# The q projection split over two later steps, its squares summed on another engine, and a second output projection one step later

## The chip, the cores and the metric

The kernel runs on the 8 cores of one Trainium2 chip. Each core handles one half (512 rows) of one of four batches; the cores don't talk to each other. The metric is the device time of the slowest core, in microseconds. The engines are called PE (matrix multiply), DVE (VectorE), ACT (ScalarE), POOL (GpSimd) and SP (the engine that issues most of the DMAs).

## The reference

The input is x of shape (4, 1024, 256), float32. The reference computes an attention layer and a gated feed-forward layer, each followed by a residual sum and a layer norm. What matters here is the attention, with 16 query heads of width 128 and one shared key and value head:

```
xn = layernorm(x, g_norm)
q = xn @ Wq                      # 16 heads x 128
k, v = split(xn @ Wkv)           # one head
q, k = l2norm(16 q) * 4, l2norm(k) * 4
out = softmax(q k^T) v           # for each head, over 1024 keys
x = layernorm(x + layernorm(out @ Wout, g_out))
x = layernorm(x + ffn(x))        # int8 weights with scales, silu(gate) * up, down
```

## The kernel before

Matrix products are made in float32 precision by splitting each operand into a high and a low part of a faster type; each product is then three passes (`PASSES`): low x high, high x low, high x high. ACT writes the high part, DVE computes the low part as a difference.

The heads are handled in eight pairs (`PAIRS`). A pair has eight steps, four for each head (`UH`). A unit is the work of a step: two blocks of 128 keys against 512 queries, so a tile of 128x1024. In step s of pair k each engine has a written order of work, and the engines meet only through semaphores:

- PE: scores of the unit two ahead (`scores(n + AHEAD)`, into one of two tiles ps_s), then the product of the current unit's probabilities with v (`second(n)`, into ps_out). At step 0 it first projects q of the next pair (`q_project`, 24 matmuls into ps_aux). At step 1 come the denominators of the previous pair, at steps 2 and 3 (`AT_Y`) the output projections of its two heads (`project`, 12 matmuls each), all three into ps_aux as well.
- ACT: for each unit two exponentials of the scores, p and p_hi (`exps`, L504 and L505). Besides, it makes high parts (wq_hi, wo_hi, oT_hi, qT_hi), evacuates q with a square and a copy of 1024 columns (`q_evac`), and multiplies q by its inverse norms in eight 128x128 instructions (`q_scale`, four for each head, at steps 1 and 2). In pairs 1 to 3 it also casts weights of the later layer, at steps 6 and 7 (`cast`).
- DVE: for each unit p_lo (`p_split`, L688), and the running sum over units, sum_a, with a fold into p_sum for each head (steps 1 and 5). Besides: the sum of q's squares at step 0 (`q_norm_sum`, L660), a transposition of q in blocks (`q_turn`), low parts, the inverses of the denominators at step 1, and the addition of a head's projected output to acc_y (`y_add`, four instructions, L751, at steps 2 and 4, `AT_Y_ADD`).
- POOL: the power -1/2 for the norms of q (`q_rsqrt`), and the split of p_sum into two parts.
- SP: the DMA of turned q from q_turns to qT32 (`q_move`) and the loads of the weights, in a fixed order.

ps_aux is one tile with several uses. A projection of an output waits until DVE has added the one before it (`y_added`); the projection of q waits for the same semaphore, for the additions of the pair before. Scores wait until ACT has finished the exponentials of the unit two before; `second` waits for p_lo of its unit; q32 is reused when both heads of the pair before were turned. Pair 0 has no output projections. The q of pairs 1 to 6 is transposed by DVE and DMA, that of pairs 0 and 7 by PE. In pair 5 the denominators of its own first head come at step 5 and their projection at step 6. After pair 5 follows an order written out by hand for the last heads, which begins with `q_project(7)`, and then the feed-forward layer.

Of the kernel before, what the change touches and what calls it, by code (L numbers as in the profile page):

```python
# [7 lines left out]
def bass_mqa_postln_swiglu_core(nc, x, g_norm, w_q, w_kv, w_out, g_out,  # L8
# [13 lines left out]
    OWN = out.shape[0]  # L22
    DH = w_kv.shape[1] // 2
# [7 lines left out]
    PAIRS = H // 2  # L31
# [25 lines left out]

    AT_Q, AT_DEN, AT_Y, AT_Y_ADD, AT_LAST_DEN, AT_LAST_Y = 0, 1, (2, 3), (2, 4), 5, 6
    AT_SCALE, AT_TURN, AT_MOVED, AT_QT = (1, 2), (1, 2), (4, 6), (4, 7)

# [5 lines left out]
    with ExitStack() as top:  # L66
# [281 lines left out]
        def _(pool):  # L348
# [23 lines left out]
            def q_rsqrt(k, hd=1):  # L372
                pool.wait_ge(q_sum, q_step(k, hd))
                n = NT if k else HT
                nc.gpsimd.tensor_tensor(q_sums(sumsq_eps, k, hd), q_sums(sumsq, k, hd), q_eps[:, 0:n], ALU.add).then_inc(q_eps_added, 1)
                pool.wait_ge(q_eps_added, q_step(k, hd))
                nc.gpsimd.tensor_tensor(q_sums(rnorm, k, hd), q_sums(sumsq_eps, k, hd), half_neg[:, 0:n], ALU.pow).then_inc(q_rnorm, 1)

# [45 lines left out]
        def _(act):  # L424
            def wq_split(k):

                act.wait_ge(wq_loaded[k % 2], 16 * (k // 2 + 1))
                if k >= 2:
                    act.wait_ge(q_mm, k - 1)
                act.activation(wq[k % 2][0][:, :, :], wq_raw[k % 2][:, :, :], ACT.Copy).then_inc(wq_hi, 1)  # L430
# [29 lines left out]
            def kt_evac(i, ps):  # L460
                act.wait_ge(kt_mm, i + 1)
                act.activation(kT[0][:, keys(i)], ps, ACT.Copy).then_inc(kt_hi, 1)

            def q_evac(k, ps):
                act.wait_ge(q_mm, k + 1)
                if k >= 2:
                    act.wait_ge(q_turned, 2 * (k - 1))
                for hd in range(1 if k else 2):
                    act.activation(q_units(q_sq, k, hd), q_units(ps, k, hd), ACT.Square).then_inc(q_squared, 1)  # L469
                if by_pe(k):  # L470
                    act.activation(q32[:, :].rearrange("p (u a j) -> p u a j", a=B, j=QUADS),
                                   ps[:, :].rearrange("p (u j a) -> p u a j", a=B, j=QUADS), ACT.Copy).then_inc(q_copied, 1)
                else:
                    act.activation(q32[:, :], ps[:, :], ACT.Copy).then_inc(q_copied, 1)

            def q_scale(k, hd):
                act.wait_ge(q_rnorm, q_step(k))
                act.wait_ge(q_copied, k + 1)
# [55 lines left out]
            for k in range(PAIRS - 2):  # L534
                for s in range(STEPS):
                    n = STEPS * k + s + AHEAD
                    if s == 0 and k >= 1:
                        out_split(2 * k - 1)
                    if s == 0 and k + 2 < PAIRS:
                        wq_split(k + 2)  # L540
                    if s == UH:
                        out_split(2 * k)
                    if s == AT_Q:
                        q_evac(k + 1, ps_aux)
                    if s == AT_MOVED[0]:
                        qt_moved_evac(k + 1, 0)
                    exps(n)
                    if s in AT_SCALE:
                        q_scale(k + 1, AT_SCALE.index(s))
# [51 lines left out]
        def _(dve):  # L601
# [70 lines left out]
            def q_norm(k, hd=1):  # L672

                dve.wait_ge(q_rnorm, q_step(k, hd))
                dve.wait_ge(q_copied, k + 1)
                n = NT if k else HT
# [129 lines left out]
            for k in range(PAIRS - 2):  # L806
                for s in range(STEPS):
                    n = STEPS * k + s + AHEAD
                    if s == 0:
                        if k >= 1:  # L810
                            out_split(2 * k - 1)
                        q_norm_sum(k + 1)
                    if s == AT_DEN and k >= 1:
# [11 lines left out]
                    p_split(n)  # L825
                    if s in AT_TURN:
                        q_turn(k + 1, AT_TURN.index(s))
                    if s == AT_LAST_DEN and k == LAST_PAIR:
# [80 lines left out]
            out_split(2 * k - 1)  # L909
            q_norm_sum(k + 1)  # L910
            p_split(n + 2)
# [142 lines left out]
        def _(pe):  # L1054
# [24 lines left out]

            def q_project(k, ps):  # L1080
                pe.wait_ge(wq_lo, k + 1)
                for t in range(HT):
# [6 lines left out]
                ins.then_inc(q_mm, 1)  # L1089

# [102 lines left out]
            for k in range(PAIRS - 2):  # L1193
                for s in range(STEPS):
                    n = STEPS * k + s
                    if s == AT_Q:
                        if k >= 1:
                            pe.wait_ge(y_added, 2 * k - 2)
                        else:
                            pe.wait_ge(k_normed, 3)  # L1200
                            pe.wait_ge(v_lo, 2)
                        q_project(k + 1, ps_aux)
                    scores(n + AHEAD)
                    if s == AT_DEN and k >= 1:
                        pe.wait_ge(q_copied, k + 2)
                        pair_denominators(k - 1)
# [57 lines left out]
            scores(n + 3)  # L1264
            pe.wait_ge(q_copied, k + 2)
            denominators(2 * k - 1)
# [108 lines left out]
```

## Time and profile before

| | |
|---|---|
| median of 3 runs | 296.43 us (295.9 to 296.48) |
| the profiled execution | 296.45 us |
| its span on the slowest core | 294.6 us (all cores 292.9 to 294.6) |
| busy, PE / DVE / ACT / POOL | 272.1 / 270.2 / 201.9 / 52.4 us |
| granted TensorE clock | 0.989 to 0.998 of full speed on all cores |

The span reaches from the first to the last instruction of the slowest core. A row of a timeline gives the start of an instruction, how long it took, its engine and line, and what it writes and reads; a bracket at the end tells how long the engine had been idle and whose end released it. Consecutive instructions of an engine overlap a little, so the cost of one in a full queue is the distance between starts.

### The profile page before, as it was taken

To read this page: it belongs to the slowest core of one execution; us is meant where nothing else is said; L and a number is where in the kernel's file an instruction comes from. 1 tells how busy PE (TensorE), PEld (TensorE's weight loads), DVE (VectorE), ACT (ScalarE), POOL (GpSimd) and SP (SyncE) were. 2 spreads that over 40 slices of the span, in tenths; PEclk is the share of its full clock that TensorE was granted. 3 is DMA by queue.
4 is the path that set the end of the run, shared out by engine and by line. 5 is a ranking of instruction groups with operands and counts; after the bars stand their busy time and mean duration, and the time that the engine had idled before them with its cause. 6 is when DMAs were issued, how large, how long until landed. Compare 5 with 4: busy or idle time off the path is not lost.

```text
span 294.6 us, 4532 instructions; the slowest of 8 cores (292.9 to 294.6 us)
## 1 busy us (share of the span) xinstructions
PE 272.1 (92%) x1595; PEld 236.2 (80%) x1595; DVE 270.2 (92%) x433; ACT 201.9 (69%) x299; POOL 52.4 (18%) x97
## 2 busy tenths in 40 slices
PE   7689999997999799979997999799999999899991
PEld 5678887786888688868886888687899999799891
DVE  5798998989998999899989998999899999999794
ACT  1486989694899489947995779675748663515560
POOL 3272210220022002200220022001203010402022
PEclk9999999999999999999999999999999999999999
DMA  5672211202020112011111110110000000000011
GB/s 148 164 137 54 71 38 37 71 0 53 21 66 8 46 27 65 11 37 34 38 35 36 37 27 12 36 36 3 0 2 0 2 1 2 0 0 2 0 39 36
DMA packets 16935, 10.53 MB, mean 36 GB/s; under 512 B 4624, under 2 KB 16400, under 8 KB 16912
## 3 DMA queue, kind: packets, MB, share of 16 engines
q1 hardware_dynamic: 16640, 10.24, 13.9%
q8 instruction: 13, 0.21, 0.3%
q14 instruction: 10, 0.08, 0.1%
q10 hardware_dynamic: 272, 0.00, 0.1%
HBM read 6.56 MB, written 0.52 MB: 24 GB/s over the span
## 4 chain that ended last, share of the span: by engine, by line
PE 31%; DVE 30%; issue 16%; ACT 15%; DMA 4%; POOL 1%; SPq 1%; DVEq 0%; POOLq 0%; ACTq 0%
PE ps_out L1137 9%; PE ps_s L1113 8%; DVE sum_a L699 6%; DVE p_lo L688 5%; ACT p_hi L505 4%; DVE acc_y L751 4%; ACT p L504 4%; PE ps_aux L1162 4%; PE ps_s L1234 3%; PE ps_aux L1087 3%; DMA wq_raw<-in_L_attn_Wq_dram 2%; DVE sum_b L900 2%; ACT q_sq L469 2%; DVE q_turns L666 1%; DMA qT<-q_turns 1%
## 5 line engine op out<-in xcount | busy, mean ns | idle before, releaser
L688 DVE TENSOR_TENSOR p_lo<-p,p_hi 128x1024 fp32r<-128x1024 f32 x60 | 72.8, 1214 | 8.9 <-ACT p_hi L505 8.9
L504 ACT ACTIVATE p<-ps_s 128x1024 f32<-128x1024 f32 x60 | 61.8, 1030 | 25.2 <-PE ps_s L1113 25.0
L505 ACT ACTIVATE p_hi<-ps_s 128x1024 fp32r<-128x1024 f32 x60 | 61.7, 1029 | 0.0
L1113 PE MATMUL ps_s<-qT_lo,kT_hi 128*128 128x512 f32 (+1 forms) x152 | 54.8, 360 | 0.4 <-ACT p_hi L505 0.4
L1113 PE MATMUL ps_s<-qT_hi,kT_lo 128*128 128x512 f32 (+1 forms) x152 | 54.4, 358 | 0.0
L1113 PE MATMUL ps_s<-qT_hi,kT_hi 128*128 128x512 f32 (+1 forms) x152 | 54.3, 358 | 0.0
L1137 PE MATMUL ps_out<-p_hi,v_lo 128*128 128x512 f32 (+1 forms) x136 | 50.8, 374 | 0.0
L1137 PE MATMUL ps_out<-p_lo,v_hi 128*128 128x512 f32 (+1 forms) x136 | 50.1, 369 | 0.0
L1137 PE MATMUL ps_out<-p_hi,v_hi 128*128 128x512 f32 (+1 forms) x136 | 49.9, 367 | 0.0
L388 POOL CAST p_sum_hl<-p_sum 128x32 fp32r<-128x32 f32 x19 | 9.0, 474 | 154.4 <-DVE p_sum L705 154.4
L1113 PEld LDWEIGHTS ps_s<-qT_lo,kT_hi 128*128 128x128 f32 x152 | 28.7, 189 | 5.7 <-issue 0.8
L1113 PEld LDWEIGHTS ps_s<-qT_hi,kT_hi 128*128 128x128 f32 x152 | 28.6, 188 | 4.4
L1113 PEld LDWEIGHTS ps_s<-qT_hi,kT_lo 128*128 128x128 f32 x152 | 28.7, 189 | 4.3
L699 DVE TENSOR_TENSOR sum_a<-sum_a,p 128x1024 f32<-128x1024 f32 x26 | 31.5, 1210 | 0.0
L1137 PEld LDWEIGHTS ps_out<-p_lo,v_hi 128*128 128x128 f32 x136 | 25.5, 188 | 4.6
L1137 PEld LDWEIGHTS ps_out<-p_hi,v_hi 128*128 128x128 f32 x136 | 25.6, 188 | 3.7
L1137 PEld LDWEIGHTS ps_out<-p_hi,v_lo 128*128 128x128 f32 x136 | 25.6, 188 | 3.7
L1162 PE MATMUL ps_aux<-wo_lo,oT_hi 128*128 128x256 f32 x62 | 18.1, 292 | 8.8 <-DVE acc_y L751 6.6
L751 DVE SCALAR_TENSOR_TENSOR acc_y<-ps_aux,rden,acc_y 128x256 f32<-128x256 f32 x58 | 24.0, 472 | 0.0
L511 ACT ACTIVATE oT_hi<-ps_out 128x512 fp32r<-128x512 f32 (+1 forms) x19 | 10.2, 538 | 18.5 <-PE ps_out L1137 14.9
L1162 PEld LDWEIGHTS ps_aux<-wo_lo,oT_hi 128*128 128x128 f32 x62 | 11.7, 189 | 11.6 <-DVE acc_y L751 8.3
L1162 PE MATMUL ps_aux<-wo_hi,oT_hi 128*128 128x256 f32 x62 | 17.3, 279 | 0.0
(180 smaller groups left out, 581.3 us busy)
## 6 DMA issues: line engine op xcount, KB each, us to landing
qT<-q_turns SPq DMA_DIRECT2D x48, 64.0 KB, 2.1
wq_raw<-in_L_attn_Wq_dram SPq DMA_DIRECT2D x8, 256.0 KB, 4.3
wo_raw<-in_L_attn_Wout_dram SPq DMA_DIRECT2D x8, 256.0 KB, 3.0
x_own<-in_L_attn_x_dram SPq DMA_DIRECT2D x2, 256.0 KB, 3.3
x_other<-in_L_attn_x_dram SPq DMA_DIRECT2D x2, 256.0 KB, 5.4
out_dram<-y SPq DMA_DIRECT2D x4, 128.0 KB, 1.8
wkv_raw<-in_L_attn_Wkv_dram SPq DMA_DIRECT2D x1, 256.0 KB, 7.2
wi_gate<-in_L_ffn_w_gate_dram SPq DMA_DIRECT2D x1, 256.0 KB, 5.8
```

The lines of the kernel that those rows point to most:

```text
L388: nc.gpsimd.tensor_copy(p_sum_hl[:, e % 2, 0, :], p_sum[e % 2][:, :]).then_inc(p_sum_hi, 1)
L504: act.activation(p32[n % NB][:, :], ps_s[n % 2][:, :], ACT.Exp, scale=SCALE)
L505: act.activation(p_hi[n % NB][:, :], ps_s[n % 2][:, :], ACT.Exp, scale=SCALE).then_inc(p_done, 1)
L511: act.activation(oT[e % 2][0][:, columns(e)], ps_out[:, bank(e)], ACT.Copy).then_inc(ot_hi, 1)
L688: nc.vector.tensor_tensor(p_lo[n % NB][:, :], p32[n % NB][:, :], p_hi[n % NB][:, :], ALU.subtract).then_inc(p_lo_done, 1)
L699: nc.vector.tensor_tensor(sum_a[:, :], sum_a[:, :], p32[j][:, :], ALU.add).then_inc(a_done, 1)
L751: return nc.vector.scalar_tensor_tensor(out=acc_y[:, t, :], in0=ps, scalar=r, in1=acc_y[:, t, :], op0=ALU.mult, op1=ALU.add)
L1087: ins = pe.matmul(ps[:, t * 2 * DH:(t + 1) * 2 * DH], xnT[a][:, c, t * P:(t + 1) * P], wq[k % 2][w][:, c, :], start=(c == 0 and m == 0), s ...
L1113: ins = pe.matmul(ps_s[n % 2][:, j * (W // per):(j + 1) * (W // per)], kT[a][:, (j0 + j) * P:(j0 + j + 1) * P], qT[k % 2][w][:, hd, q], st ...
L1137: ins = pe.matmul(ps_out[:, q], v[a][:, t, :], (p_hi, p_lo)[w][n % NB][:, j * (W // per):(j + 1) * (W // per)], start=(t == 0 and m == 0), ...
L1162: ins = pe.matmul(y_ps(e)[:, i * D:(i + 1) * D], oT[e % 2][a][:, t * P:(t + 1) * P], wo[k % 2][w][:, hd, :], start=(m == 0), stop=(m == 2))
L1234: ins = pe.matmul(gate_up_ps(u, m), wg[m][:, c, o * P:(o + 1) * P], x2T[a][:, c, g * HQ:(g + 1) * HQ], start=(c == 0 and a == 1), stop=(c ...
```

## The change

The second output projection of a pair goes from step 3 to step 4, and its addition from step 4 to step 5. The projection of q for pairs 2 to 6 goes from step 0 of the pair before to steps 6 and 7 of the pair before that, in two parts of 12 matmuls. ACT copies each part to q32 and then squares it out of q32 in four 128x128 instructions that also sum (`accum_out`); the square of 1024 columns and the sum on DVE go. For pairs 1 and 7 the projection stays where it was, but its squares are summed by eight such instructions. The two scalings and turns of q are at steps 0 and 1 rather than 1 and 2 (in pair 0 as before), and wq_lo is made at step 3 rather than 5. Several semaphores count by two because q comes in two parts.

```
-    AT_Q, AT_DEN, AT_Y, AT_Y_ADD, ... = 0, 1, (2, 3), (2, 4), 5, 6
-    AT_SCALE, AT_TURN, AT_MOVED, AT_QT = (1, 2), (1, 2), (4, 6), (4, 7)
+    AT_Q, AT_DEN, AT_Y, AT_Y_ADD, ... = 0, 1, (2, 4), (2, 5), 5, 6
+    AT_Q_PARTS, AT_WQ = (6, 7), 3
+    AT_MOVED, AT_QT = (4, 6), (4, 7)
...
+        def scale_step(k, hd):
+            return hd + (1 if k == 1 else 0)
+        def in_parts(k):
+            return 2 <= k <= PAIRS - 2
...
+            def q_square_sums(k, parts):
+                act.wait_ge(q_copied, q_step(k, parts[-1]))
+                if k >= 2:
+                    act.wait_ge(q_rnorm, q_step(k - 1))
+                for u in range(parts[0] * HT, (parts[-1] + 1) * HT):
+                    ins = act.activation(q_sq[:, u * DH:(u + 1) * DH], q32[:, u * DH:(u + 1) * DH], ACT.Square, accum_out=sumsq[:, u:u + 1])
+                ins.then_inc(q_sum, len(parts))
...
+            def q_evac_part(k, i, ps):
+                act.wait_ge(q_mm, q_step(k, i))
+                act.wait_ge(q_turned, 2 * (k - 1))
+                part_of = slice(i * OWN, (i + 1) * OWN)
+                act.activation(q32[:, part_of], ps[:, part_of], ACT.Copy).then_inc(q_copied, 1)
+                q_square_sums(k, (i,))
...
     # ACT, step s of pair k
-                    if s == AT_Q:
+                    if s == AT_Q and k == 0:
                         q_evac(k + 1, ps_aux)
+                    if s in AT_Q_PARTS and in_parts(k + 2):
+                        q_evac_part(k + 2, AT_Q_PARTS.index(s), ps_aux)
                     ...
                     exps(n)
...
     # DVE, step s of pair k
-                        q_norm_sum(k + 1)
...
+                    if s == AT_WQ and k + 2 < PAIRS:
+                        wq_split(k + 2)
...
     # PE, step s of pair k
-                    if s == AT_Q:
+                    if s == AT_Q and k == 0:
+                        pe.wait_ge(k_normed, 3)
+                        pe.wait_ge(v_lo, 2)
+                        q_project(k + 1, ps_aux)
+                    if s in AT_Q_PARTS and in_parts(k + 2):
                         if k >= 1:
-                            pe.wait_ge(y_added, 2 * k - 2)
+                            pe.wait_ge(y_added, 2 * k)
                         else:
-                            pe.wait_ge(k_normed, 3)
-                            pe.wait_ge(v_lo, 2)
-                        q_project(k + 1, ps_aux)
+                            pe.wait_ge(q_copied, 4)
+                        q_project(k + 2, ps_aux, (AT_Q_PARTS.index(s),))
                     scores(n + AHEAD)
```

## Rows read from the trace of the kernel before

**Rows 1.** Part 1 of the page, busy time: us, share of the span, instructions.

```profile
PE 272.1 (92%) x1595; PEld 236.2 (80%) x1595; DVE 270.2 (92%) x433; ACT 201.9 (69%) x299; POOL 52.4 (18%) x97
```

**Rows 2.** Groups by cost: busy us, mean ns of one, then idle time before them.

```profile
L1162 PE MATMUL ps_aux<-wo_lo,oT_hi 128*128 128x256 f32 x62 | 18.1, 292 | 8.8 <-DVE acc_y L751 6.6 <-DVE acc_y L750 1.6 <-DVE den_own L734 0.6
```

**Rows 3.** Timeline of PE, pair 2 and the start of pair 3.

```profile
99.65 0.39 PE L1162 MATMUL ps_aux<-wo_lo,oT_hi 128*128 128x256 f32 x1 [1.66 <-DVE acc_y L751]
...
105.36 0.39 PE L1113 MATMUL ps_s<-qT_lo,kT_hi 128*128 128x512 f32 x1
...
108.12 0.39 PE L1113 MATMUL ps_s<-qT_lo,kT_hi 128*128 128x512 f32 x1
...
113.66 0.28 PE L1087 MATMUL ps_aux<-wq_lo,xnT_hi 128*128 128x256 f32 x1
...
116.52 0.40 PE L1113 MATMUL ps_s<-qT_lo,kT_hi 128*128 128x512 f32 x1
...
129.56 0.39 PE L1162 MATMUL ps_aux<-wo_lo,oT_hi 128*128 128x256 f32 x1 [1.66 <-DVE acc_y L751]
```

**Rows 4.** Timeline of DVE, the same stretch.

```profile
99.51 1.21 DVE L688 TENSOR_TENSOR p_lo<-p,p_hi 128x1024 fp32r<-128x1024 f32 x1
...
103.51 1.65 DVE L751 SCALAR_TENSOR_TENSOR acc_y<-ps_aux,rden,acc_y 128x256 f32<-128x256 f32 x4
...
105.08 0.68 DVE L744 TENSOR_TENSOR oT_lo<-ps_out,oT_hi 128x512 fp32r<-128x512 f32 x1
...
106.27 1.22 DVE L688 TENSOR_TENSOR p_lo<-p,p_hi 128x1024 fp32r<-128x1024 f32 x1
...
107.41 1.22 DVE L699 TENSOR_TENSOR sum_a<-sum_a,p 128x1024 f32<-128x1024 f32 x1
...
112.47 0.65 DVE L714 TENSOR_TENSOR wq_lo<-wq_raw,wq_hi 128x512 fp32r<-128x512 f32 x1
...
118.33 1.21 DVE L660 TENSOR_REDUCE sumsq<-q_sq 128x8 f32<-128x1024 f32 x1
...
120.57 1.23 DVE L688 TENSOR_TENSOR p_lo<-p,p_hi 128x1024 fp32r<-128x1024 f32 x1 [1.03 <-ACT p_hi L505]
...
124.87 0.70 DVE L666 STREAM_TRANSPOSE q_turns<-q 128x512 f32<-128x512 f32 x1
...
125.50 1.18 DVE L699 TENSOR_TENSOR sum_a<-sum_a,p 128x1024 f32<-128x1024 f32 x1
...
127.89 1.62 DVE L751 SCALAR_TENSOR_TENSOR acc_y<-ps_aux,rden,acc_y 128x256 f32<-128x256 f32 x4
```

**Rows 5.** Timeline of ACT, the same stretch.

```profile
106.93 1.03 ACT L504 ACTIVATE p<-ps_s 128x1024 f32<-128x1024 f32 x1 [0.83 <-PE ps_s L1113]
...
112.04 1.06 ACT L445 ACTIVATE w_up<-wi_up 128x1024 fp32r<-128x1024 int8 x1
...
115.75 0.61 ACT L511 ACTIVATE oT_hi<-ps_out 128x512 fp32r<-128x512 f32 x1
...
116.75 1.05 ACT L469 ACTIVATE q_sq<-ps_aux 128x1024 f32<-128x1024 f32 x1
...
118.56 1.07 ACT L504 ACTIVATE p<-ps_s 128x1024 f32<-128x1024 f32 x1
...
122.70 1.27 ACT L481 ACTIVATE q<-q,rnorm 128x128 f32<-128x128 f32 x4
```

**Rows 6.** Timeline of ACT, pair 0.

```profile
30.62 1.04 ACT L469 ACTIVATE q_sq<-ps_aux 128x1024 f32<-128x1024 f32 x1
...
44.70 0.63 ACT L486 ACTIVATE qT_hi<-qT 128x512 fp32r<-128x512 f32 x1 [1.83 <-DMA qT<-q_turns]
```

**Rows 7.** Timeline of DVE and PE, pair 5 and the start of the tail.

```profile
193.15 1.65 DVE L751 SCALAR_TENSOR_TENSOR acc_y<-ps_aux,rden,acc_y 128x256 f32<-128x256 f32 x4
...
205.66 0.28 PE L1087 MATMUL ps_aux<-wq_lo,xnT_hi 128*128 128x256 f32 x1
```

**Rows 8.** Busy time by stretch: its length, then PE, PEld, DVE, ACT, POOL.

```profile
206.00:236.00 30.00, 30.00 (x218) 27.96 (x216) 28.50 (x40) 20.50 (x26) 5.35 (x7) 1.00 0.00 1
```

More of the change, by code:

```diff
@@ L374, in q_rsqrt @@
                 n = NT if k else HT
-                nc.gpsimd.tensor_tensor(q_sums(sumsq_eps, k, hd), q_sums(sumsq, k, hd), q_eps[:, 0:n], ALU.add).then_inc(q_eps_added, 1)
+                nc.gpsimd.tensor_tensor(q_sums(sumsq_eps, k, hd), q_sums(sumsq, k, hd), q_eps[:, 0:n], ALU.add).then_inc(q_eps_added, 2 if k else 1)
                 pool.wait_ge(q_eps_added, q_step(k, hd))
-                nc.gpsimd.tensor_tensor(q_sums(rnorm, k, hd), q_sums(sumsq_eps, k, hd), half_neg[:, 0:n], ALU.pow).then_inc(q_rnorm, 1)
+                nc.gpsimd.tensor_tensor(q_sums(rnorm, k, hd), q_sums(sumsq_eps, k, hd), half_neg[:, 0:n], ALU.pow).then_inc(q_rnorm, 2 if k else 1)
             def wq_split(k):
@@ L428, in wq_split @@
                 if k >= 2:
-                    act.wait_ge(q_mm, k - 1)
+                    act.wait_ge(q_mm, 2 * (k - 1))
                 act.activation(wq[k % 2][0][:, :, :], wq_raw[k % 2][:, :, :], ACT.Copy).then_inc(wq_hi, 1)
@@ L462, in kt_evac @@
                 act.activation(kT[0][:, keys(i)], ps, ACT.Copy).then_inc(kt_hi, 1)
+            def q_square_sums(k, parts):
[5 more added lines that the diff above has]
+                ins.then_inc(q_sum, len(parts))
             def q_evac(k, ps):
-                act.wait_ge(q_mm, k + 1)
+                act.wait_ge(q_mm, 2 * (k + 1))
                 if k >= 2:
                     act.wait_ge(q_turned, 2 * (k - 1))
-                for hd in range(1 if k else 2):
-                    act.activation(q_units(q_sq, k, hd), q_units(ps, k, hd), ACT.Square).then_inc(q_squared, 1)
+                for hd in range(0 if k else 2):
+                    act.activation(q_units(q_sq, k, hd), q_units(ps, k, hd), ACT.Square).then_inc(q_squared, 2 if k else 1)
                 if by_pe(k):
                     act.activation(q32[:, :].rearrange("p (u a j) -> p u a j", a=B, j=QUADS),
-                                   ps[:, :].rearrange("p (u j a) -> p u a j", a=B, j=QUADS), ACT.Copy).then_inc(q_copied, 1)
+                                   ps[:, :].rearrange("p (u j a) -> p u a j", a=B, j=QUADS), ACT.Copy).then_inc(q_copied, 2)
                 else:
-                    act.activation(q32[:, :], ps[:, :], ACT.Copy).then_inc(q_copied, 1)
+                    act.activation(q32[:, :], ps[:, :], ACT.Copy).then_inc(q_copied, 2)
+                if k:
+                    q_square_sums(k, (0, 1))
+            def q_evac_part(k, i, ps):
[4 more added lines that the diff above has]
+                q_square_sums(k, (i,))
             def q_scale(k, hd):
                 act.wait_ge(q_rnorm, q_step(k))
-                act.wait_ge(q_copied, k + 1)
+                act.wait_ge(q_copied, 2 * (k + 1))
                 for t in range(HT):
@@ L547, in _ @@
                     exps(n)
-                    if s in AT_SCALE:
-                        q_scale(k + 1, AT_SCALE.index(s))
+                    for hd in range(2):
+                        if s == scale_step(k + 1, hd):
+                            q_scale(k + 1, hd)
                     if s == AT_MOVED[1]:
@@ L674, in q_norm @@
                 dve.wait_ge(q_rnorm, q_step(k, hd))
-                dve.wait_ge(q_copied, k + 1)
+                dve.wait_ge(q_copied, 2 * (k + 1))
                 n = NT if k else HT
@@ L825, in _ @@
                     p_split(n)
-                    if s in AT_TURN:
-                        q_turn(k + 1, AT_TURN.index(s))
+                    for hd in range(2):
+                        if s == scale_step(k + 1, hd):
+                            q_turn(k + 1, hd)
                     if s == AT_LAST_DEN and k == LAST_PAIR:
@@ L909, in _ @@
             out_split(2 * k - 1)
-            q_norm_sum(k + 1)
             p_split(n + 2)
@@ L1078, in k_transpose, with q_project @@
                 ins.then_inc(kt_mm, 1)
-            def q_project(k, ps):
+            def q_project(k, ps, parts=(0, 1)):
                 pe.wait_ge(wq_lo, k + 1)
-                for t in range(HT):
+                for t in range(parts[0] * PT, (parts[-1] + 1) * PT):
                     if k == 0 and t % PT == 0:
@@ L1088, in q_project @@
                                             wq[k % 2][w][:, c, :], start=(c == 0 and m == 0), stop=(c == C - 1 and m == 2))
-                ins.then_inc(q_mm, 1)
+                ins.then_inc(q_mm, len(parts))
             def q_transpose(k, hd, ps):
@@ L1264, in _ @@
             scores(n + 3)
-            pe.wait_ge(q_copied, k + 2)
+            pe.wait_ge(q_copied, 2 * (k + 2))
             denominators(2 * k - 1)
```

12 lines of the change are left out of this document (5 added, 7 removed).

## The prediction

> **What bounds the kernel now.** I read part 1 of the page first. The reader is to see that PE and DVE are both at 92% of the span and ACT at 69% [rows 1]: two engines are near the bound, so the order between them matters more than either sum. The groups by cost then say where PE stands still: of 8.8 us ahead of the output projections (L1162), 6.6 end with acc_y of L751 [rows 2]; the rest is the like wait of pair 1 (L750) and one on den_own in pair 5. In PE's timeline the wait is the one at step 3: the pair's second projection needs ps_aux, which the addition of the first still reads. PE idles 1.66 us before 99.65 and before 129.56 [rows 3], and so in each of the five pairs 1 to 5, about 8.2 us in all. A pair takes 129.56 - 99.65 = 29.9 us. PE's own work in it is 8 steps of 2.77 (105.36 to 108.12), 2.86 for q (113.66 to 116.52) and two projections of 1.4: 27.9.
>
> DVE is as full. From 118.33 it sums the squares (1.21 us) and then idles 1.03 for the exponentials of step 0 [rows 4]. So that sum is hidden today: without it DVE would wait longer for the same instruction. What fixes the pair is a loop: exponentials of step 0 (call their end, when the p_lo of step 0 may start, E0; here 120.57), DVE's order up to the first y addition, done at 129.51, then PE's second projection and the next steps.
>
> **The change part by part.** The time of a pair is again a loop, and I follow it from the new wait. PE now projects q two steps before the pair's end, and at step 6 waits for both y additions, because q goes into ps_aux too. The second addition has moved from DVE's step 4 to step 5, ahead of that step's p_lo. Call its end T.
>
> From E0 to T, on DVE alone. Up to the first addition the rows take 129.51 - 120.57 = 8.94 us; the second q_turns, now in step 1, adds 0.63 (124.87 to 125.50). From there to the old place of the second addition 99.51 to 103.51 is 4.00, less that turn: 3.37. Then come what the second addition is newly behind: wq_lo 0.57 (0.65 less an overlap; it moved from step 5 to 3), oT_lo and qT_lo 1.19 (105.08 to 106.27), p_lo 1.14 (106.27 to 107.41), sum_a 1.14, and the addition itself 1.65 (103.51) [rows 4]. With 0.1 because the first turn, now in step 0, waits for four scalings of 1.17 spaced on ACT against 1.14 of p_lo beside them, that is 18.7 us.
>
> From T to the next E0, on PE and ACT. PE alone: both parts of q, two steps, and the scores of step 0: 2.86 + 5.54 + 1.38 = 9.8. ACT starts 0.2 after the end of the scores (105.36 + 1.38 against 106.93) and an instruction of 1024 columns costs it 0.905 from start to start (two from 116.75 to 118.56) and 1.03 in full, so its two exponentials take 1.94 until p_lo may start, and 1.83 ahead of another instruction [rows 3, 5]. So the floor is 11.9, and a pair lasts at least 18.7 + 11.9 = 30.6, already above 29.9. In the trace of before step 6 begins at 108.12, 17.5 after its E0, where the new order can't begin it before 18.7.
>
> On ACT stand two parts of q ahead of the exponentials of steps 6 and 7. A part is a copy of 512 columns, 0.60 as oT_hi (115.75), 0.11 to be seen by its own engine (an estimate: the tail of an instruction and a semaphore), and four squares of 128 columns with a sum. The trace has no square with a sum. The bounds: a 128x128 scaling, the nearest row, takes (1.27 - 0.40)/3 = 0.29 from start to start (four in 1.27 at 122.70, mean 0.40 of one) [rows 5]; without a scale operand it might be 0.20; unoverlapped and with a read of the accumulator as long as half of it, 0.60. I take 0.35, the nearest row plus a little for that read. A part is then 0.71 + 1.40 = 2.11. The old square of 1024 columns (0.90 from start to start, 116.75) goes.
>
> ACT's chain after T: first part ready 1.43 + 0.2 = 1.63; part 2.11; exponentials 1.83; qT_hi 0.52; part 2.11; exponentials 1.83; oT_hi and wq_hi 1.00 (115.75 to 116.75); exponentials of step 0 1.94: E0 = T + 13.0. That exceeds the floor by 1.1. Pairs 1 to 3 have two weight casts of 0.95 (112.04) between, both in this chain: + 1.9 [rows 5]. So a loop takes 31.7, and 33.6 where the casts fall. In before these casts cost nothing, since the loop ended on PE's wait.
>
> For the squares, the Trainium skill (ScalarE: Activation LUTs, section "What ACT_TABLE_LOAD costs") gives for an ACTIVATE without pointer operands 186 ns plus 0.833 ns a column, with 93 ns of overlap with its neighbour; the 0.60 of a 512-column one agrees. By it a square would be 0.20 apart, the accumulator's read left aside, and the whole kernel would come to 306 instead of 315.
>
> Pair 0. Here the squares of pair 1 go to ACT as well: from 30.62 today a square and a copy, 1.81; then a copy 1.04, 0.10 and eight squares 2.80: 3.94, so everything behind on ACT is 2.13 later. ACT has no gap until it waits for the moved q at 44.70; that DMA hangs on the same scaling, so the gap isn't slack: 46.83 [rows 6]. From there: qT_hi 0.54, two exponentials 3.62, wo_hi 0.52, and the ACT chain from its first part (2.11 + 1.83 + 0.52 + 2.11 + 1.83 + 1.00 + 1.94): E0 = 62.85, T = 81.55 in pair 1. Then three loops with casts, 100.8: 182.35 in pair 4, and one of 31.7: the second addition of pair 5 ends at 214.05, against 193.15 + 1.65 = 194.8 now [rows 7]. In pair 5 PE meets this wait after the scores of step 5 (ahead of the denominators). Then: second product 1.4, scores 1.38, projection 1.45, three more pieces 4.2: q of pair 7 at 222.5, against 205.66: + 16.85.
>
> Tail. Eight squares replace a square and DVE's sum. q's sums are ready 3.94 + 3.06 = 7.0 after the projection starts, where now square, sum and waits take 5.5: 1.5 later. PE is busy 30.00 of 30.00 us behind [rows 8], so nothing takes it back; DVE has 1.5 idle there, so I keep 1.5, from 0.5 to 2.1.
>
> What is moved otherwise: the wq DMA is issued behind an earlier wq_lo, but in SP's queue it stands behind wo_load, which still waits for step 6; the q DMAs of the first head go a step sooner; POOL's pow stands between the sums of step 5 and those of step 1, both at least 3 us away. None of these is on the loop. PE's former wait at step 3 becomes one of about 1.3 at step 4, inside the time that PE has to spare.
>
> Sum: 294.6 + 16.85 + 1.5 = 312.95 span. The profiled execution took 296.45 us with its span of 294.6, so 1.85 lie around it: 314.8, which I round to 315.0. The median shown is 296.43, the same for this purpose.
>
> **The rivals.** (1) Cheap squares. At 0.29 each the sum is 0.06 x 65 = 3.9 less (each 0.1 us counts for 0.8 in five loops, 1.6 in pairs 0 and 1, and 0.9 in the tail): 311. At 0.20 it is about 306, and if ACT is never behind and the casts find a gap, every loop is at its floor of 30.6: about 300. For it: ACT is only 69% busy. Against: the squares sit in the stretch of the loop where PE and ACT alternate. (2) Dear squares, 0.50 to 0.60: 325 to 331. (3) The other side: y's second addition comes in time for step 6. Then the five waits of 1.66 go and nothing new comes: PE's 27.9 a pair sets the time, 296.45 - 8.2 + 1 for pair 0's ACT = 289. For it: 1.66 is PE's only gap in a pair, and DVE loses 1.2 of work. Any gain at all needs a T less than 18.0 after E0, even with ACT at its floor (29.9 - 11.9), and the whole of it one by 15.8 (17.5 less the wait of 1.66), so 2.9 us less of DVE than I count between the two. Against: the rows of DVE are the same instructions in the new order. (4) The new wait is just as long as the old one: within 0.2%. This is also where it would land if the parts of q filled PE's new wait.
>
> **How the numbers follow.** The forecast, squares between 0.29 and 0.47: 311 to 323, 0.60. Rival 1: 0.17 (300 to 311). Rival 2: 0.08. Rival 3: 0.11. Rival 4: 0.04. Range 302 to 325: it takes in nearly all of rival 1 and the edge of 2, and leaves 3, 4 and the dearest squares out. A measurement of this kernel tells about 0.2%, 0.6 us: faster 0.11, same 0.04, slower 0.85.
>
> **What would show it.** In the changed profile: PE's timeline with a gap of about 3 us ahead of the first q matmul of step 6, ended by acc_y; none or about 1 us at the second projection; DVE idle 4 to 5 us a pair, before the p_lo of steps 6 and 7; squares at 0.35 apart; pairs 1 to 3 about 2 us longer than the next. Wrong would be: no gap at step 6, or a pair under 29.9, or DVE without idle time.

## The result and the profile after

The changed kernel takes 320.36 us, the median of 4 runs (318.71 to 323.96), against 296.46 for the kernel before: a ratio of 1.077, 95% interval 1.073 to 1.081. In some executions of any of these kernels the cores of one die, or of both, have a lower granted clock and take longer, as here in the run of 323.96 (0.81 to 0.84): the ratios and all times from here on leave such runs out (the changed kernel then stands at 320.08), and where every run has them, the times of the die at full clock are compared. The profiled execution took 320.08 us and its span is 318.3. The forecast was 315.0, within 302 to 325, and slower.

Part 1 of the page of the changed kernel, busy time as in [rows 1]:

```profile
PE 283.7 (89%) x1595; PEld 244.7 (77%) x1595; DVE 262.2 (82%) x426; ACT 211.3 (66%) x409; POOL 47.5 (15%) x97
```

DVE lost 8 us of work and 10 points of its share. PE executes the same 1595 matmuls and yet is busy 11.6 us more: it ran slower. The waits of PE in the changed kernel (sum, times, longest):

```profile
PE ps_aux L1115 <- DVE acc_y L780: 10.2, 4, 2.6
PE ps_aux L1190 <- DVE den_own L752: 5.2, 4, 1.6
PE ps_aux L1172 <- DVE acc_y L780: 4.3, 1, 4.3
```

The waits of 1.66 at the second projection [rows 2, 3] are gone. In their place q's first part (L1115) waits 2.56 for acc_y, four times, and pair 5's denominators (L1172) wait 4.29. PE's timeline around one of these waits and in pair 5, as in [rows 3, 7]:

```profile
101.00 0.35 PE L1190 MATMUL ps_aux<-wo_lo,oT_hi 128*128 128x256 f32 x1 [1.59 <-DVE den_own L752]
...
116.32 0.58 PE L1115 MATMUL ps_aux<-wq_lo,xnT_hi 128*128 128x256 f32 x1 [2.56 <-DVE acc_y L780]
...
117.13 0.41 PE L1115 MATMUL ps_aux<-wq_lo,xnT_hi 128*128 128x256 f32 x1
117.34 0.41 PE L1115 MATMUL ps_aux<-wq_hi,xnT_lo 128*128 128x256 f32 x1
...
119.05 0.55 PE L1141 MATMUL ps_s<-qT_lo,kT_hi 128*128 128x512 f32 x1
...
150.55 0.58 PE L1115 MATMUL ps_aux<-wq_lo,xnT_hi 128*128 128x256 f32 x1 [2.56 <-DVE acc_y L780]
...
217.58 0.30 PE L1172 MATMUL ps_aux<-p_sum_hl,same_row 128*128 128x64 f32 x1 [4.29 <-DVE acc_y L780]
...
227.73 0.28 PE L1115 MATMUL ps_aux<-wq_lo,xnT_hi 128*128 128x256 f32 x1
```

A loop lasts 34.24 us (116.32 to 150.55), where a pair took 29.9. The first part of q lasts 2.73 (116.32 to 119.05), and its matmuls start 0.21 apart; half of the 24 of pair 7, from 227.73, take 1.43. The windows around it give the reason (columns as in [rows 8]; PEclk is the third number from the end):

```profile
115.00:116.00 1.00, 0.00 (x0) 0.00 (x0) 1.00 (x4) 0.00 (x0) 0.00 (x0) 0.98 0.00 0
116.00:117.00 1.00, 0.68 (x3) 0.68 (x4) 1.00 (x2) 0.00 (x0) 0.00 (x0) 0.50 0.00 0
...
120.00:121.00 1.00, 1.00 (x6) 0.83 (x5) 0.00 (x0) 1.00 (x7) 0.34 (x2) 1.00 0.00 0
```

From the end of the gap until past 119 the clock granted to TensorE is 0.50, the lower of its two levels (1.2 GHz); at 120 it is full again. The same execution has the counterpart. PE's timeline on core 7:

```profile
78.26 0.39 PE L1115 MATMUL ps_aux<-wq_lo,xnT_hi 128*128 128x256 f32 x1 [2.56 <-DVE acc_y L780]
78.48 0.28 PE L1115 MATMUL ps_aux<-wq_hi,xnT_lo 128*128 128x256 f32 x1
...
111.25 0.58 PE L1115 MATMUL ps_aux<-wq_lo,xnT_hi 128*128 128x256 f32 x1 [2.55 <-DVE acc_y L780]
```

There the first gap is just as long, the full clock stays, and the loop takes 32.99; the next, from 111.25, runs at half clock and takes 34.25. So a loop has one gap and two lengths, and core 5, the slowest, met the half clock each time. Of the 32 such gaps on the eight cores 28 were followed by it; the four others are the first ones of cores 1, 3, 4 and 7.

ACT's timeline over the same stretch, as in [rows 5]:

```profile
119.29 0.60 ACT L499 ACTIVATE q<-ps_aux 128x512 f32<-128x512 f32 x1 [4.41 <-PE ps_aux L1115]
119.92 0.31 ACT L477 ACTIVATE q_sq<-q 128x128 f32<-128x128 f32 x1
120.13 0.19 ACT L477 ACTIVATION_READ_ACCUMULATOR q_sq<-q 128x1 f32 x1
120.23 0.29 ACT L477 ACTIVATE q_sq<-q 128x128 f32<-128x128 f32 x1
120.43 0.19 ACT L477 ACTIVATION_READ_ACCUMULATOR q_sq<-q 128x1 f32 x1
...
121.10 1.01 ACT L530 ACTIVATE p<-ps_s 128x1024 f32<-128x1024 f32 x1
```

A part costs ACT 1.81 us (119.29 to 121.10; the second one the same): a copy, then four pairs of a square and a read of the accumulator, 0.30 apart. The exponentials stand behind it, and DVE stands behind the exponentials. DVE's timeline, as in [rows 4]:

```profile
114.61 1.65 DVE L780 SCALAR_TENSOR_TENSOR acc_y<-ps_aux,rden,acc_y 128x256 f32<-128x256 f32 x4
...
123.05 1.23 DVE L717 TENSOR_TENSOR p_lo<-p,p_hi 128x1024 fp32r<-128x1024 f32 x1 [3.24 <-ACT p_hi L531]
...
128.13 1.23 DVE L717 TENSOR_TENSOR p_lo<-p,p_hi 128x1024 fp32r<-128x1024 f32 x1 [2.65 <-ACT p_hi L531]
...
131.91 1.23 DVE L717 TENSOR_TENSOR p_lo<-p,p_hi 128x1024 fp32r<-128x1024 f32 x1 [0.81 <-ACT p_hi L531]
...
148.85 1.65 DVE L780 SCALAR_TENSOR_TENSOR acc_y<-ps_aux,rden,acc_y 128x256 f32<-128x256 f32 x4
```

DVE idles 6.7 us in every loop and then has no idle time from 131.91 to the end of the addition at 150.50. In these 18.6 us the engine that everybody will wait for at step 6 is itself full.

### The profile page after: what moved, and what is told of

Same layout as the page of the kernel before. It is cut to its first block, busy times and chain, and to the rows that moved or that the text cites. A ratio compares the mean times of both kernels' runs of the same rounds, so it can differ in the third digit from the quotient of the medians.

```text
span 318.3 us, 4664 instructions; the slowest of 8 cores (313.3 to 318.3 us)
## 1 busy us (share of the span) xinstructions
PE 283.7 (89%) x1595; PEld 244.7 (77%) x1595; DVE 262.2 (82%) x426; ACT 211.3 (66%) x409; POOL 47.5 (15%) x97
## 4 chain that ended last, share of the span: by engine, by line
DVE 41%; ACT 21%; PE 18%; issue 17%; DMA 2%; POOL 1%; DVEq 0%; POOLq 0%; SPq 0%; ACTq 0%
DVE p_lo L717 8%; DVE sum_a L728 7%; DVE acc_y L780 6%; ACT q_sq L477 5%; ACT p_hi L531 5%; PE ps_aux L1115 4%; ACT p L530 4%; PE ps_s L1265 3%; DVE sum_a L723 3%; PE ps_out L1165 2%; ACT q L499 2%; DVE oT_lo L773 2%; DVE q_turns L695 2%; DMA x_own<-in_L_attn_x_dram 2%; PE ps_s L1115 2%
## 5 line engine op out<-in xcount | busy, mean ns | idle before, releaser
L717 DVE TENSOR_TENSOR p_lo<-p,p_hi 128x1024 fp32r<-128x1024 f32 x60 | 72.3, 1214 | 35.1 <-ACT p_hi L531 35.1
L531 ACT ACTIVATE p_hi<-ps_s 128x1024 fp32r<-128x1024 f32 x60 | 61.5, 1024 | 0.0
L1141 PE MATMUL ps_s<-qT_lo,kT_hi 128*128 128x512 f32 (+1 forms) x152 | 56.1, 369 | 0.7 <-DVE qT_lo L711 0.3
L1141 PEld LDWEIGHTS ps_s<-qT_lo,kT_hi 128*128 128x128 f32 x152 | 29.5, 194 | 7.1 <-issue 2.3
L395 POOL CAST p_sum_hl<-p_sum 128x32 fp32r<-128x32 f32 x19 | 7.7, 405 | 177.8 <-DVE p_sum L734 177.8
L1141 PEld LDWEIGHTS ps_s<-qT_hi,kT_lo 128*128 128x128 f32 x152 | 29.4, 194 | 4.0
L1115 PE MATMUL ps_aux<-wq_lo,xnT_hi 128*128 128x256 f32 x56 | 18.6, 333 | 10.2 <-DVE acc_y L780 10.2
L1115 PEld LDWEIGHTS ps_aux<-wq_lo,xnT_hi 128*128 128x128 f32 x56 | 12.7, 227 | 12.4 <-DVE acc_y L780 11.9
```

Source lines behind the costliest of these rows:

```text
L531: act.activation(p_hi[n % NB][:, :], ps_s[n % 2][:, :], ACT.Exp, scale=SCALE).then_inc(p_done, 1)
L717: nc.vector.tensor_tensor(p_lo[n % NB][:, :], p32[n % NB][:, :], p_hi[n % NB][:, :], ALU.subtract).then_inc(p_lo_done, 1)
L1141: ins = pe.matmul(ps_s[n % 2][:, j * (W // per):(j + 1) * (W // per)], kT[a][:, (j0 + j) * P:(j0 + j + 1) * P], qT[k % 2][w][:, hd, q], st ...
```

## The experiments

Two theories stood at the start. One: the time comes from the loop of the prediction, DVE's stretch up to the second addition plus ACT's chain behind it, lengthened by the half clock. The other: the late y steps do the harm, and the squares hardly matter. I took the parts of the change singly, then one suspected cost at a time.

**The y steps alone**, put into the kernel before.

```
-    ... AT_Y, AT_Y_ADD ... = (2, 3), (2, 4)
+    ... AT_Y, AT_Y_ADD ... = (2, 4), (2, 5)
```

> The kernel before with one edit: the second output projection of a pair at step 4 and its addition at step 5. My theory: the changed kernel is slow because PE's q projection at step 6 waits for that addition, not because of the move itself. Here q is still projected at step 0 of the next pair, so nothing waits for the addition early; PE's five gaps of 1.66 us at step 3 go, and the pair is set by DVE's 28.6 us of work: 5 x 1.3 less, one to two back in pair 5, where the denominators of step 5 wait for it: 291 us. Rival (moving the addition behind more DVE work is what costs): 300 us or more. Rival (the gap only moves): 296.

No gain came: measured 297.98 against 297.02, ratio 1.0031 (1.0010 to 1.0052). Waits of PE, and the window of pair 5:

```profile
PE ps_aux L1087 <- DVE wq_lo L714: 4.6, 5, 1.0
PE ps_aux L1144 <- DVE acc_y L751: 3.7, 1, 3.7
```

```profile
192.00:202.00 10.00, 6.33 (x18) 4.74 (x18) 8.66 (x14) 2.60 (x4) 0.83 (x2) 0.66 0.03 8
```

A pair went from 29.9 to 29.19 (83.60 to 112.79): the 1.66 turned into 0.97 before q, which now waits for wq_lo. All of it was lost in pair 5. There the old steps for the denominators (5) and the last projection (6) come directly behind the late addition; PE waits 3.67, and the mean clock of the 10 us around that wait is 0.66. So the late y steps alone are not what made the kernel slow.

**The squares on ACT alone**, put into the kernel before for pairs 1 to 7.

```
+    for u in range(2 * HT):
+        ins = act.activation(q_sq[:, u*DH:...], q32[:, u*DH:...], ACT.Square, accum_out=sumsq[:, u:u + 1])
     # DVE
-                        q_norm_sum(k + 1)
```

> The kernel before with one edit: for pairs 1 to 7 q is copied by ACT and its squares are summed by eight 128x128 ACT instructions with an accumulator output (0.295 us each, as the changed kernel's trace has them) in place of one square of 1024 columns on ACT and a sum of 1.21 us on DVE. Theory: the ACT work lies in the loop (DVE waited for the exponentials of step 0 already), 1.5 us a pair more, seven pairs: 307 us. Rival (DVE's sum was on the path, so the trade is even): 296 to 298.

Measured 311.47, ratio 1.0488 (1.0453 to 1.0523): 14.4 us of the 23.6, from an edit that takes work off the fuller engine. DVE's timeline, then PE's, then the window behind the gap of 1.84:

```profile
128.79 1.23 DVE L695 TENSOR_TENSOR p_lo<-p,p_hi 128x1024 fp32r<-128x1024 f32 x1 [3.73 <-ACT p_hi L512]
```

```profile
98.48 0.35 PE L1167 MATMUL ps_aux<-wo_lo,oT_hi 128*128 128x256 f32 x1 [0.97 <-DVE den_own L730]
...
104.76 0.39 PE L1167 MATMUL ps_aux<-wo_lo,oT_hi 128*128 128x256 f32 x1 [1.84 <-DVE acc_y L758]
...
131.50 0.35 PE L1167 MATMUL ps_aux<-wo_lo,oT_hi 128*128 128x256 f32 x1 [0.97 <-DVE den_own L730]
```

```profile
106.00:108.00 2.00, 2.00 (x8) 1.68 (x7) 2.00 (x3) 0.00 (x0) 0.00 (x0) 0.53 0.09 22
```

Before, DVE idled 1.03 ahead of this p_lo with the sum of 1.21 hidden in front of it [rows 4]; now it idles 3.73. Eight squares of 0.30 and a copy stand ahead of the exponentials of step 0, on the path. The pair from 98.48 to 131.50 also fell to half clock (0.53) behind the gap of 1.84 and took 33.02; the next one, 131.50 to 162.95, kept the full clock and took 31.45. So the squares cost 1.55 a pair where PE keeps its clock and 3.1 where it doesn't, and the second theory, in which they hardly matter, is out.

**The change with the old y steps.**

```
-    AT_Y, AT_Y_ADD = (2, 4), (2, 5)
+    AT_Y, AT_Y_ADD = (2, 3), (2, 4)
```

> The changed kernel with the second output projection back at step 3 and its addition back at step 4. My theory: the addition then ends 15.3 us after the first p_lo of a pair may start, PE reaches step 6 only after 18.0, so the 2.56 us gap at step 6 and the half clock behind it go, and the 4.3 us gap in pair 5; the old gap at step 3 is back. A loop is 18.0 + 14.3 = 32.3 us with casts, 30.4 without: 308 us. Rival (the squares on ACT are the whole cost): no gain, 318 to 320.

Measured 313.01, ratio 1.056 (1.049 to 1.063), 7 us less, where 12 were expected. PE's timeline and the window behind the gap of 1.83, on the profiled core:

```profile
98.84 0.36 PE L1190 MATMUL ps_aux<-wo_lo,oT_hi 128*128 128x256 f32 x1 [1.60 <-DVE den_own L752]
105.11 0.38 PE L1190 MATMUL ps_aux<-wo_lo,oT_hi 128*128 128x256 f32 x1 [1.83 <-DVE acc_y L780]
132.67 0.36 PE L1190 MATMUL ps_aux<-wo_lo,oT_hi 128*128 128x256 f32 x1 [1.58 <-DVE den_own L752]
```

```profile
106.00:108.00 2.00, 2.00 (x10) 1.90 (x10) 2.00 (x3) 0.00 (x0) 0.00 (x0) 0.50 0.00 0
```

The wait at step 6 did go, but the old gap is back at step 3 and the half clock comes behind it: a loop takes 33.83 (98.84 to 132.67), and on core 5, where the full clock stayed once, 32.28 (95.69 to 127.97), just the 32.3 expected. Over the squares alone the q parts cost about 1.5 us, and the late y steps on top of both about 7.1 (320.1 less 313.0), where alone they cost 0.9: the edits do not add up. Between the profiled executions (spans of 318.3 and 312.1) only 1.5 us of the 6.2 lie in the loops. 2.8 lie in pair 5: from the second part of q in pair 4 (190.35 and 186.97) to q of pair 7 (227.73 and 221.54) it takes 37.38 against 34.57. The other 1.9 were there before the first of these gaps, a late start of the profiled core that the section on the prediction comes back to.

**PE kept busy in the gap.** Eight matmuls that nobody reads stand ahead of the wait at step 6, in pairs 1 to 4.

```
+                            if s == AT_Q_PARTS[0]:
+                                pe.wait_ge(p_done, n + 1)
+                                warm_up(8, ps_s[n % 2][:, 0:OWN], xnT[0][:, 0, :])
```

> The changed kernel, with eight matmuls of 512 columns on PE ahead of its wait at step 6 in pairs 1 to 4, written to the score tile that the next scores overwrite (1.85 us of the 2.56 us gap; they compute nothing that is used). Theory: the granted clock of 0.5 for the first part of q comes from the idle time before it; with PE at work in the gap the part takes 1.43 instead of 2.7 us, each of the loops 1.26 us less: 315 us. Rival (the clock falls whatever PE does there, or its cost isn't on the path): 320.

Measured 314.48, ratio 1.057 (1.051 to 1.063). PE's waits and timeline, and the window behind:

```profile
PE ps_aux L1115 <- DVE acc_y L780: 3.0, 4, 0.8
```

```profile
113.87 0.39 PE L1115 MATMUL ps_aux<-wq_lo,xnT_hi 128*128 128x256 f32 x1 [0.73 <-DVE acc_y L780]
```

```profile
114.00:116.00 2.00, 2.00 (x15) 1.91 (x16) 2.00 (x2) 0.40 (x1) 0.00 (x0) 1.00 0.00 0
```

The addition comes no sooner, but the part behind it runs at full clock and the loop takes 33.01 (80.86 to 113.87) and not 34.24. That is 1.23 a loop, 4.9 in four, of the 5.6 us between the two kernels; the rest does not come from the loops, since from the wait in pair 5 to q of pair 7 it even takes 10.93 (211.44 to 222.37) instead of 10.15. The half clock is shown as a cause (the loop of 33.01 is that of core 7 at full clock, 32.99, to within 0.02). That what is left comes near the predicted 315.0, which had no half clock in it, is in part chance: the fall of the clock in pair 5 is still in it, and the squares cost less than predicted.

**The sums back on DVE**, in two halves, ACT squaring 512 columns in one instruction.

```
+                act.activation(q_sq[:, part_of], ps[:, part_of], ACT.Square).then_inc(q_squared, 1)
-                q_square_sums(k, (i,))
     # DVE
+                nc.vector.tensor_reduce(sumsq[:, ...], q_sq[:, ...], AX.X, ALU.add).then_inc(q_sum, 1)
```

> The changed kernel with the squares as before: for each part of q one ACT square of 512 columns from ps_aux and a DVE sum of it (at steps 6 and 7, ahead of p_lo), for pairs 1 and 7 whole, as in the kernel before. The q parts at steps 6 and 7 and the late second projection stay. Theory: a part costs ACT about 1.0 us instead of the 1.84 that the trace shows, twice in the loop between PE's wait and the first p_lo of the next pair, 1.7 less per loop in five loops, 1.5 in pair 0 and 1.3 in the tail; the DVE sums (0.6 each) fall into its idle time before the p_lo of steps 6 and 7: 309 us. Rival (PE's wait at step 6 sets the time whatever ACT does): 317 or more.

Measured 311.15, ratio 1.050 (1.047 to 1.053). PE's gap at step 6 stays at 2.56 four times. The loops are 33.32 with the half clock (111.49 to 144.81) and 31.78 without (to 176.59), against 34.24 and 32.99 with the squares summed on ACT. So in the new order the choice of the engine for the sums is worth 0.9 to 1.2 a loop. 31.78 at full clock is still 1.9 above 29.9; the next two experiments look for that in the place of the q parts and of the casts behind them.

**The q parts behind the step's own work**: on PE behind scores and `second`, on ACT behind exponentials and casts.

```
     # ACT
-                    if s in AT_Q_PARTS and in_parts(k + 2):
-                        q_evac_part(k + 2, AT_Q_PARTS.index(s), ps_aux)
                     exps(n)
                     ...
+                    if s in AT_Q_PARTS and in_parts(k + 2):
+                        q_evac_part(k + 2, AT_Q_PARTS.index(s), ps_aux)
     # PE: the same, behind second(n)
```

> The changed kernel with the parts of q behind the scores and the second product of steps 6 and 7 on PE, and their copies and squares behind the exponentials and casts on ACT. Theory: PE's wait for the second addition then stands behind work that DVE and ACT are waiting for, and a loop is PE's way from the first addition: 29.5 us, 30.3 with casts, no half clock; the squares still cost 1.5 in pair 0 and the tail: 300 us. Rival (the place in the queue doesn't matter, the work does): 313 or more.

Measured 304.91, ratio 1.027 (1.024 to 1.030): 15.2 us back by order alone, of the 20 expected. Waits of PE and DVE:

```profile
PE ps_aux L1190 <- DVE den_own L752: 7.0, 5, 1.6
PE ps_aux L1172 <- DVE acc_y L780: 4.3, 1, 4.3
```

```profile
DVE p_lo L717 <- ACT p_hi L531: 16.9, 8, 4.7
```

The same wait of DVE came to 35.1 us in the changed kernel. PE no longer waits at step 6, and a loop takes 30.14 (94.39 to 124.53). The 4.29 in pair 5 is untouched.

**The casts early**, at steps 2 and 3.

```
-                    if k >= 1 and s in (6, 7) and ...
+                    if k >= 1 and s in (2, 3) and ...
```

> The changed kernel with the six weight casts of pairs 1 to 3 at steps 2 and 3 instead of 6 and 7. Theory: at steps 6 and 7 they stand in the ACT chain between PE's wait and the next pair's first p_lo, 0.95 us each and 1.9 a loop; at steps 2 and 3 ACT is idle: 3 x 1.6 to 1.9 less, 315 us. Rival (ACT at 66% has room for them anywhere): 320.

Measured 314.18, ratio 1.056 (1.051 to 1.061). Here the loops are 32.77 with a stretch at half clock (112.20 to 144.97) and 31.19 without (to 176.16). Against 34.24 and 32.99 that is 1.5 and 1.8 less, of the 1.9 expected: two casts of 0.95 do stand in the chain. In this kernel the fall of the clock came later, about 1.4 us behind the start of the part at 112.20: the windows of 1 us from 112 to 115 read 1.00, 0.81 and 0.50.

**A version from the good part**: the kernel before with the late y steps in pairs 1 to 4 only, and wq_lo at step 3.

```
+        def at_y(k):
+            return AT_Y if k == LAST_PAIR else (2, 4)
+        def at_y_add(k):
+            return AT_Y_ADD if k == LAST_PAIR else (2, 5)
```

> The kernel before with three edits: second projection at step 4 and addition at step 5 in pairs 1 to 4, both at their old steps 3 and 4 in pair 5, and DVE's wq_lo at step 3 in place of 5. Theory: with the steps moved alone a pair took 29.19 us instead of 29.9 and then stood 0.97 at wq_lo ahead of q, and all of it was lost to a 3.67 us gap and a half clock in pair 5; here the gap of pair 5 stays 1.66 and the one at wq_lo goes: 28.6 us a pair, 5 us less, 291.5 us. Rival (DVE's order moves the loss elsewhere, to p_lo): 294 to 297.

Measured 295.42 against 296.88, ratio 0.9953 (0.9935 to 0.9971): faster than both kernels, clear of the noise, but by 0.5% where 291.5 us were expected. A pair takes 29.33 (109.38 to 138.71) and not 28.6, and in pair 5 the gap of 1.61 became one of 2.78. In a pair PE waits at most 0.58; it is DVE that now has a gap in its timeline:

```profile
121.22 1.21 DVE L694 TENSOR_TENSOR p_lo<-p,p_hi 128x1024 fp32r<-128x1024 f32 x1
123.24 0.71 DVE L672 STREAM_TRANSPOSE q_turns<-q 128x512 f32<-128x512 f32 x1 [0.82 <-ACT q L487]
```

The turn of q's first head waits for its scaling on ACT, while a sum of 1.2 that needs nothing stands right behind it.

**That turn behind the sum.**

```
-                    if s in AT_TURN:
-                        q_turn(k + 1, AT_TURN.index(s))
+                    if s == AT_TURN[1]:
+                        q_turn(k + 1, 1)
                     ...                       # sum_a of the step
+                    if s == AT_TURN[0]:
+                        q_turn(k + 1, 0)
```

> The kernel of y_late_but_last with one more edit: in pairs 0 to 5 DVE's first turn of q comes after the sum of step 1 instead of before it. Theory: in y_late_but_last DVE is the bound (28.5 us of starts in a pair of 29.33), and stands 0.82 only at that turn, which waits for ACT's scaling; with a sum in front of it the wait is covered: 28.6 us a pair, 3 us less than y_late_but_last: 292. Rival (ACT's order then sets the pair, or the turned q comes too late by 0.4): 295.

This gave 313.18 against 314.38 for the kernel before, at granted clocks of 0.84 to 0.94 on all cores of both, and nothing can be read from it. It was repeated (the turn is DVE's, though the expectation calls it ScalarE's):

> The same kernel as y_late_turn_behind, timed beside its own runs of before: the y steps late in pairs 1 to 4, pair 5 as before, and ScalarE's first turn copy issued behind the sum of step 1. If the 0.82 us that DVE waits at that copy in y_late_but_last is on the path, four pairs give back up to 3.3 us: 292. If the copy only passes the wait to the next instruction of the loop: 295.4, as y_late_but_last. I take 293.5.

The medians, 310.42 and 310.93, are those of cores 0 to 3 at a clock of 0.83 to 0.87, so cores 4 to 7 are compared. Two of them in the profiled execution:

```profile
core 4: 286.7 us, clock 0.997
...
core 6: 287.3 us, clock 0.989
```

The slowest core of this die has a median of 287.2 over 6 runs (286.7 to 289.6), and with the kernel before of 293.5 over 7 runs (293.2 to 294.2): 6.3 us or 2.1% less. One pair on core 4, first as a window, then from DVE's timeline:

```profile
97.90:126.19 28.29, 28.29 (x148) 23.70 (x147) 28.05 (x37) 24.28 (x35) 5.77 (x6) 1.00 0.15 39
...
120.01 1.22 DVE L705 TENSOR_TENSOR sum_a<-sum_a,p 128x1024 f32<-128x1024 f32 x1
121.14 0.71 DVE L672 STREAM_TRANSPOSE q_turns<-q 128x512 f32<-128x512 f32 x1
```

PE is busy 28.29 of 28.29 us and DVE 28.05. Four pairs shorter by 1.6 than 29.9 are 6.4, as much as the gain. With 1.85 around the span it would be 289, and I had taken 293.5: the wait of 0.82 was not passed on, PE's last gap of the pair (0.55 to 0.58) went with it, and the 2.78 in pair 5 became 1.74. There is no time of all eight cores at full clock for this kernel, and no interval; the gain is shown for one die.

**The change with pair 5 at its old y steps.**

```
+        def at_y(k):
+            return (2, 3) if k == LAST_PAIR else AT_Y
```

> The changed kernel with pair 5 alone back at the old steps (second projection at 3, addition at 4). Theory: the gap of 4.29 us before the denominators of step 5 in pair 5 and the half clock behind it (the way from the addition to the next q took 10.2 us instead of 8.45) go; a gap of 1.7 to 1.9 at step 3 comes: 4 us less, 316. Rival (pair 5 is bound by DVE, so the gap only moves): 319 or more.

This gave 318.47 at granted clocks of 0.86 to 0.95, from which nothing can be read. It was repeated:

> The same kernel as last_pair_back, timed beside its own runs of before: the change in pairs 1 to 4, pair 5 with the old steps for its y projections. The gap of 4.29 us before pair 5's denominators and the half clock behind it go (about 10.2 - 8.45 + 2 = 3.8 us): 316.5. If pair 5's chain on DVE sets its end anyway, 320.

Measured 317.59 as the median; cores 4 to 7 kept their clock in three of the four runs, and the slowest of them took 312.7, 313.1 and 313.7. In the profiled execution they took 310.3 to 313.1, in that of the changed kernel 313.3 to 318.3. PE's timeline in pair 5 on core 6, then the window behind the gap on core 6 and on core 7:

```profile
204.66 0.45 PE L1196 MATMUL ps_aux<-wo_lo,oT_hi 128*128 128x256 f32 x1 [2.19 <-DVE acc_y L786]
...
222.57 0.28 PE L1121 MATMUL ps_aux<-wq_lo,xnT_hi 128*128 128x256 f32 x1
```

```profile
204.00:208.00 4.00, 3.34 (x14) 3.25 (x15) 4.00 (x6) 0.45 (x1) 0.00 (x0) 0.60 0.05 13
204.00:208.00 4.00, 4.00 (x24) 3.42 (x23) 4.00 (x6) 1.25 (x3) 0.00 (x0) 1.00 0.00 0
```

The gap is 2.19 instead of 4.29, but from the last q of step 6 (180.63 here, 184.79 in the changed kernel) to q of pair 7 it is 41.94 instead of 42.94: 1.0 of the 3.8 hoped for. But on core 6 the clock fell behind the new gap as well. On core 7 it stayed at 1.00 behind a gap of 2.22, and from the second part of q in pair 4 to q of pair 7 it takes 34.60 (185.19 to 219.79), against 36.10 on core 6 (186.47 to 222.57) and 37.38 in the changed kernel (190.35 to 227.73). So of the 3.8 the place of the wait gives back about 1.0 to 1.3, the clock another 1.5 where it stays, and the remaining 1 to 1.3 is not explained by a run.

## Why the prediction was right where it was, and where it missed

**Bound, and the loop from E0 to T: right.** The path goes through DVE's order up to the second addition: 18.6 measured (131.91 to 150.50), 18.7 predicted, and in between DVE has no idle time. The new wait stands at step 6, ended by acc_y, with 2.56 where "about 3 us" was written. At full clock the loops are 32.99 and, without casts, 31.19 (the casts early), against 33.6 and 31.7 in the sum.

**From T to E0: the size missed, by two errors of opposite sign.** With casts 14.9 was predicted, 15.65 measured. Taken apart along ACT's rows: the first part reached ACT 3.03 after T and not 1.63, that is + 1.4, almost all of it the half clock (a part of 2.73 and not 1.43), which the sum had no term for. The two parts cost 1.81 each and not 2.11, - 0.6: the squares are 0.30 apart where 0.35 was taken. The rest lies within 0.05. A loop was 34.24 instead of 33.6, and the last, without casts, 32.8 (184.79 to 217.58) instead of 31.7.

**The squares.** The nearest row, a scaling of 128 columns at 0.29 apart, was the right price (0.295), and the surcharge for reading the accumulator the wrong step. The rule of the Trainium skill (ScalarE: Activation LUTs, section "What ACT_TABLE_LOAD costs") gives 186 ns + 0.833 ns a column, from which 0.293 us is the estimate for a square by itself; the trace agrees with 0.29 to 0.31. The distance of 0.20 that follows from its overlap did not hold with a sum: the trace shows a second instruction, ACTIVATION_READ_ACCUMULATOR, of 0.19 us behind each square.

**The casts: right.** 1.9 predicted, 1.8 measured between loops of full clock.

**Pair 0 and pair 5.** T in pair 1 was at 82.0, predicted 81.55, and that is luck: two errors cancel. On the profiled core ACT's exponentials of the second unit of pair 0 began 2.8 later than before (30.55 against 27.77), and pair 0 itself was overrated by some 2.3. The late start is in large part again the half clock: on core 5 it stood from 10 to 17 us, where the first 24 matmuls of q took 5.0 us and on the other cores 3.0 to 3.4. On those PE's first wait at step 6 ended at 77.84 to 79.78 and not at 82.08. From pair 5's addition to q of pair 7 it took 10.2 (217.52 to 227.73) against 8.45: 1.75 more. Around the end of the gap of 4.29 the clock falls as well (0.67 in the window from 217 to 221); that all of the 1.75 is the clock was not tried, but with the smaller gap of 2.2 pair 5 was 1.5 shorter where the full clock stayed.

**The tail: right.** 90.57 from q of pair 7 to the end against 88.94 before: + 1.63, predicted + 1.5.

**The sum.** 312.95 of span predicted, 318.3 measured: + 0.5 up to pair 1's T, + 3.0 in four loops (135.50 against 132.5), + 1.75 in pair 5, + 0.1 in the tail. The mechanism held, and the term missing from it is the clock: 1.23 in each of four loops and the late start of 2.8, against which stand the cheaper squares and the 2.3 too much in pair 0.

**What did not come as described.** The wait of 1.3 at the second projection never came. Instead PE waits 1.59 at the first one, for den_own: q no longer stands between step 0 and step 2, so PE arrives before the denominators. DVE has no idle time in that stretch, so the wait is not on the path as I read it. DVE idles 6.7 us a loop, not 4 to 5.

**The rivals.** Cheap squares was right on the price of a square, 0.29, and wrong on the time: its 311 was not reached even where PE was kept busy (314.5). The other side (289) was ruled out rightly for this change, whose DVE stretch is 18.6 and not under 18.0. But as a mechanism it is real: the version of the last but one experiment ends at a span of 287.2 on its die, which with 1.85 around it is 289. The waits that the rival named are gone in pairs 1 to 4, and 1.74 is left in pair 5. That version leaves q and its squares where they were. And the weight of a square's price was added up wrongly: behind pair 1's T the sum has four loops, and the parts of pair 0 stand in its 1.6 already, so 0.1 us a square counts for about 5.7 us and not 6.5. The squares at 0.29 would then give 311.6 and not 311.

## What to carry to other kernels

Work moved to the engine with the lower share of busy time costs what it is longer there, where that engine stands on the path: here ACT was 69% busy, and 2.4 us of squares a pair in place of one of 0.9, ahead of the exponentials, made a pair 1.55 us longer, and up to 3.1 with the clock behind the longer gap, 14 us in all. A wait is not removed by a later place for the waiting work if the work that releases it moves later as well; look at which instruction in front of the releaser itself waits: in this kernel one turn put behind one sum, with the late y steps, gave 2.1% on the one die compared. And a gap of PE can have two prices, its length and the clock behind it.

## What the runs showed of the hardware

The clock behind a gap of PE is not a function of the gap alone. At one and the same gap of 2.56 the granted clock was 0.50 by the end of the gap (core 5, every loop), fell about 1.4 us behind it (the casts early) or not at all (core 7, first loop), and where it fell a loop was 1.23 to 1.6 us longer. It fell at 28 of the 32 gaps of the changed kernel's profiled execution. With the squares alone it fell in a pair with gaps of 0.97 and 1.84, and in the next one with the same gaps it kept 1.00; with gaps of about 1.6 and 1.85 (the old y steps) a pair took 33.83 us where it fell and 32.28 where it stayed. On the profiled core of the kernel before, with gaps of 1.66, the mean clock is 0.998, and behind the 0.73 of the kernel with PE kept busy it is 1.00. What decides between the cases was not settled.

A square with a sum is two rows on ACT, 0.29 to 0.31 us and 0.19 us, and costs 0.295 from start to start at 128 columns. Eight of them take 2.4 us, more than the square of 1024 columns (0.90) and DVE's sum (1.21) that they replaced.
